# Graph aggregation in plain fp32, another spread of blocks and combined groups, two sorted rows per partition

## The diff under test

- The aggregation multiplies `xn` and the transposed adjacency in plain fp32, eight products per group; the split copies of both are gone. ScalarE writes the high part of `agg` from the accumulator, VectorE takes the low part from the accumulator, and then ScalarE copies `agg` itself.
- `Plan` gives iteration 32, which has no graph group, a weight of 2 (`FREE`) when the blocks of a chunk are spread: 5, 5, 5, 4, 4, 8 for the fourth chunk.
- One group is combined per iteration before iteration 27, two from there to 32, three later; the last iteration is 39. Groups are combined between blocks, and the store of a group stands between blocks too.
- A block's 256 sorted rows lie two consecutive rows per partition.

```diff
@@ -21,7 +21,9 @@
 BS = 256
 SCATTER_GROUPS = 3
 TAIL_BLOCKS = 8
-TAIL_COMBINE = 2
+TAIL_COMBINE = 3
+LATE = 5
+FREE = 2
 
 
 class Plan:
...
@@ -63,8 +65,12 @@
             later = [a for a in self.avail if a > it]
             if it > NG:
                 k = min(left, TAIL_BLOCKS)
+            elif later:
+
+                room = [1 if i < NG else FREE for i in range(it, later[0])]
+                k = -(-left * room[0] // sum(room))
             else:
-                k = -(-left // (later[0] - it)) if later else left
+                k = left
             self.run[it] = list(range(n, n + k))
             for m in range(n, n + k):
                 self.it_of[m] = it
...
@@ -76,7 +82,7 @@
             it = max(it, self.it_of[n0 + nb - 1] + 1)
             g = g0
             while g < g0 + ng:
-                k = 1 if it <= NG else TAIL_COMBINE
+                k = 1 if it < NG - LATE else 2 if it <= NG else TAIL_COMBINE
                 self.combine.setdefault(it, [])
                 k = max(0, min(k - len(self.combine[it]), g0 + ng - g))
                 self.combine[it] += list(range(g, g + k))
...
@@ -86,6 +92,19 @@
         self.iterations = max(self.combine) + 1
 
         assert [g for i in sorted(self.combine) for g in self.combine[i]] == list(range(NG))
+
+    def units(self, it):
+
+        u = [g * 4 + b for g in self.at(self.combine, it) for b in range(4)]
+        front = 2 if it < self.NG else 0
+        front, u = u[:front], u[front:]
+        among = []
+        blocks = len(self.at(self.run, it))
+        for k in range(blocks):
+            now = -(-len(u) // (blocks - k)) if k else 0
+            among.append(u[:now])
+            u = u[now:]
+        return front, among, u
 
     def row_of(self, n):
 
...
@@ -233,8 +252,7 @@
         adj_in = sb("adj_in", [P, 2, GB, N])
         xn = sb("xn", [P, GB, D])
         quad = xn[:, :, :].rearrange("p b d -> p (b d)").rearrange("p (k t) -> p k t", k=KC)
-        xn_hi, xn_lo = sb("xn_hi", [P, GB, D], F32R), sb("xn_lo", [P, GB, D], F32R)
-        adjT_hi, adjT_lo = sb("adjT_hi", [P, GB, N], F32R), sb("adjT_lo", [P, GB, N], F32R)
+        adjT = sb("adjT", [P, GB, N])
         agg = sb("agg", [P, KC, T])
         agg_hi, agg_lo = sb("agg_hi", [P, KC, T], F32R), sb("agg_lo", [P, KC, T], F32R)
         y = sb("y", [P, NA, T])
...
@@ -356,7 +374,8 @@
         def block_rows(dram, n):
             c = plan.chunk_of[n]
             k = plan.row_of(n) - plan.chunks[c][2]
-            return dram[c % 2][k * BS:(k + 1) * BS, :].rearrange("(t p) d -> p t d", p=P)
+
+            return dram[c % 2][k * BS:(k + 1) * BS, :].rearrange("(p t) d -> p t d", p=P)
 
         def burst(it):
 
...
@@ -507,11 +538,9 @@
                     sp.dma_start(xn2_dram[q], xn2[:, :, :].rearrange("p b d -> p (b d)")).then_inc(S["norm_out"], 16)
                     sp.wait_ge(S["res"], GB * (q + 1))
                     sp.dma_start(x2_dram[q], x2[:, :, :].rearrange("p b d -> p (b d)")).then_inc(S["res_out"], 16)
-                for g in plan.at(plan.combine, it):
-                    if g >= 2:
-                        sp.wait_ge(S[f"out{g % 2}"], 16 * (g // 2))
-                    sp.wait_ge(S["res_out"], 16 * (g + 1))
-                    sp.dma_start(res[:, g % 2, :, :], x2_dram[g].rearrange("p (b d) -> p b d", b=GB)).then_inc(S[f"res{g % 2}"], 16)
+                combined = plan.at(plan.combine, it)
+                for g in combined[:2]:
+                    load_res(g)
                 for n in plan.rows_first(it):
                     chunk_rows(n)
                     load_rows(n)
...
@@ -710,6 +745,9 @@
 
                 def copy_agg(c):
                     act.wait_ge(S["agg"], K(n, c))
+                    act.activation(agg_hi[:, c, :], X[c][:, :], ACT.Copy).then_inc(S["agg_hi"], 1)
+
+                    act.wait_ge(S["agg_lo"], K(n, c))
                     act.activation(agg[:, c, :], X[c][:, :], ACT.Copy).then_inc(S["agg_sb"], 1)
 
                 def copy_xT(c):
...
@@ -727,7 +765,7 @@
                     act.wait_ge(S["adjT"], n + 1)
                     if n >= 1:
                         act.wait_ge(S["agg"], K(n - 1, KC - 1))
-                    act.activation(adjT_hi[:, :, :].rearrange("p b n -> p (b n)"), X[0][:, :], ACT.Copy).then_inc(S["adj_hi"], 1)
+                    act.activation(adjT[:, :, :].rearrange("p b n -> p (b n)"), X[0][:, :], ACT.Copy).then_inc(S["adj_sb"], 1)
                 if gnn:
                     silu(1)
                     high(1)
...
@@ -736,11 +774,6 @@
                 if gnn:
                     silu(2)
                     high(2)
-                if nxt:
-                    act.wait_ge(S["xn"], GB * (n + 1))
-                    if n >= 1:
-                        act.wait_ge(S["agg"], K(n - 1, KC - 1))
-                    act.activation(xn_hi[:, :, :], xn[:, :, :], ACT.Copy).then_inc(S["xn_hi"], 1)
                 if gnn:
                     silu(3)
                     high(3)
...
@@ -986,6 +1019,7 @@
             def square_form(n):
                 for c in range(KC):
                     dve.wait_ge(S["V"], K(n, c))
+                    dve.wait_ge(S["agg_sb"], K(n, c))
                     dve.scalar_tensor_tensor(out=quad[:, c, :], in0=X[c][:, :], scalar=c2_col[:, c:c + 1], in1=agg[:, c, :],
                                              op0=ALU.add, op1=ALU.mult).then_inc(S["P"], 1)
 
...
@@ -1040,10 +1074,6 @@
                     sum_stats(q)
                 if gnn:
                     low(0)
-                if nxt:
-                    dve.wait_ge(S["adj_hi"], n + 1)
-                    dve.tensor_tensor(adjT_lo[:, :, :].rearrange("p b n -> p (b n)"), X[0][:, :],
-                                      adjT_hi[:, :, :].rearrange("p b n -> p (b n)").bitcast(F32), ALU.subtract).then_inc(S["adj_lo"], 1)
                 if gnn:
                     scaled(2)
                     low(1)
...
@@ -1080,9 +1110,6 @@
                 if placed is not None:
                     place_slots(placed, 1)
                     place_slots(placed, 2)
-                if nxt:
-                    dve.wait_ge(S["xn_hi"], n + 1)
-                    dve.tensor_tensor(xn_lo[:, :, :], xn[:, :, :], xn_hi[:, :, :].bitcast(F32), ALU.subtract).then_inc(S["xn_lo"], 1)
                 if gnn:
                     scaled(5)
                     low(4)
...
@@ -1105,25 +1132,19 @@
                     scaled(7)
                 if routed is not None:
                     route(routed, 1)
-                units = [u for k in plan.at(plan.combine, it) for u in range(k * GB, (k + 1) * GB)]
+                front, among, rest = plan.units(it)
                 if gnn:
                     low(6)
-                    for u in units[:2]:
+                    for u in front:
                         combine(u)
-                    units = units[2:]
                 if routed is not None:
                     route(routed, 2)
                 if gnn:
                     low(7)
                 if nxt:
                     for c in range(KC):
-                        dve.wait_ge(S["agg_sb"], K(n, c))
-                        if n >= 1 and c == 0:
-                            dve.wait_ge(S["hid"], J(n - 1, NJ - 1))
-                            dve.wait_ge(S["V"], 2 * n)
-                        dve.tensor_copy(agg_hi[:, c, :], agg[:, c, :]).then_inc(S["agg_hi"], 1)
                         dve.wait_ge(S["agg_hi"], K(n, c))
-                        dve.tensor_tensor(agg_lo[:, c, :], agg[:, c, :], agg_hi[:, c, :].bitcast(F32), ALU.subtract).then_inc(S["agg_lo"], 1)
+                        dve.tensor_tensor(agg_lo[:, c, :], X[c][:, :], agg_hi[:, c, :].bitcast(F32), ALU.subtract).then_inc(S["agg_lo"], 1)
                         if c == 0 and n + 1 < NG:
                             row_stats(n + 1)
                 for m in plan.turned_first(it)[:1]:
...
@@ -1156,11 +1177,9 @@
                         rms_diagonal(n)
                     if k == 1 and gnn and burst(it):
                         sum_stats(it)
-                    if k >= 1:
-                        for u in units[:1]:
-                            combine(u)
-                        units = units[1:]
-                for u in units:
+                    for u in among[k]:
+                        combine(u)
+                for u in rest:
                     combine(u)
                 if placed is not None:
                     place_slots(placed, 6)
...
@@ -1305,15 +1324,17 @@
                             pe.wait_ge(S["rb"], g + 1)
                     cs = slice(c * P, (c + 1) * P)
                     for b in range(GB):
-                        mm = three(X[c][:, b * N:(b + 1) * N], xn_hi[:, b, cs], xn_lo[:, b, cs], adjT_hi[:, b, :], adjT_lo[:, b, :], True, True)
+                        mm = pe.matmul(X[c][:, b * N:(b + 1) * N], xn[:, b, cs], adjT[:, b, :], start=True, stop=True, skip_group_check=True)
                     mm.then_inc(S["agg"], 1)
 
```

(41 more changed lines are left out.)

## The computation

```python
xn  = layernorm(x)                                        # [128,128,256]
agg = eps * xn + einsum('bnm,bmd->bnd', adj, xn)
h   = silu(rmsnorm(agg @ W1 + b1) * rms_w)                # 256 -> 1024
x   = x + h @ W2 + b2                                     # 1024 -> 256
t   = layernorm(x)                                        # 16384 tokens
p   = softmax(t @ router.T); top 2 of 8 experts, weights renormalized
y   = t + sum over the two of weight * (gelu(t @ w1[e] + b1[e]) @ w2[e] + b2[e])
out = x + y
```

## Where the time went without the edit

| | before |
|---|---|
| time, median of 3 | 2040.68 us (2038.07 to 2040.87) |
| profiled execution | 2041.02 us, its span 2039.3 us |
| TensorE busy | 1746.8 us, 86% |
| VectorE busy | 1385.0 us, 68% |
| ScalarE busy | 900.2 us, 44% |
| GpSimd busy | 752.2 us, 37% |
| DMA packets | 233488, 359.77 MB, 176 GB/s |
| packets under 2 KB | 185312 |

### Profiler output for the unedited kernel

How to read it: one execution, slowest core, us unless ns; L and a number is a source line. 1 busy time by engine, 2 the same in 40 slices (tenths; PEclk the granted TensorE clock), 3 DMA queues, 4 the chain that set the end, 5 groups by cost and what they waited for, 6 DMA issues and landing times. The chain is left out here.

```text
span 2039.3 us, 34882 instructions
## 1 busy us (share of the span) xinstructions
PE 1746.8 (86%) x12007; PEld 1585.7 (78%) x12007; DVE 1385.0 (68%) x3047; ACT 900.2 (44%) x1489; POOL 752.2 (37%) x689
## 2 busy tenths in 40 slices
PE   5989898879999999999889999899999996478860
PEld 4767777768998888888878888888888886467760
DVE  3777677766777767777777777787777776265453
ACT  1444343335554545554444555444455553244430
POOL 1221121661111652333476222266422237472246
PEclk7998999999999999999999999999999998698995
DMA  5343523344333556444566544555644467698886
GB/s 194 108 172 135 174 90 103 131 146 151 112 135 126 180 174 196 161 130 152 192 231 211 161 136 139 174 173 205 224 148 151 135 215 268 212 295 263 274 289 193
DMA packets 233488, 359.77 MB, mean 176 GB/s; under 512 B 20528, under 2 KB 185312, under 8 KB 233184
## 3 DMA queue, kind: packets, MB, share of 16 engines
q1 hardware_dynamic: 208496, 290.37, 43.1%
q0 software_dynamic: 24576, 67.14, 9.9%
q10 hardware_dynamic: 240, 0.03, 0.0%
HBM read 344.88 MB, written 154.14 MB: 245 GB/s over the span
## 5 line engine op out<-in xcount | busy, mean ns | idle before, releaser
L614 POOL DMA_INDIRECT late<-ys,slot x256 | 261.1, 1020 | 193.5 <-issue 88.1
L1209 PE MATMUL O<-W_hi,act_hi 128*128 128x256 f32 x1024 | 305.8, 299 | 13.8 <-DVE act_lo L1026 13.4
L600 POOL DMA_INDIRECT xs<-late,slot x256 | 259.1, 1012 | 126.5 <-issue 74.1
L1210 PE MATMUL O<-W_lo,act_hi 128*128 128x256 f32 x1024 | 292.5, 286 | 0.0
L1211 PE MATMUL O<-W_hi,act_lo 128*128 128x256 f32 x1024 | 292.1, 285 | 0.0
L774 ACT ACTIVATE gelu<-F,b_of 128x256 f32<-128x256 f32 x340 | 142.9, 471 | 333.5 <-PE F L1211 302.1
L1026 DVE TENSOR_TENSOR act_lo<-y,act_hi 128x512 fp32r<-128x512 f32 x256 | 189.2, 739 | 132.3 <-ACT act_hi L709 130.2
L1144 DVE TENSOR_TENSOR gelu_lo<-gelu,gelu_hi 128x512 fp32r<-128x512 f32 x170 | 117.4, 691 | 202.9 <-ACT gelu_hi L779 202.7
L1209 PE MATMUL F<-bT_hi,w_in 128*128 128x256 f32 x680 | 216.8, 319 | 42.9 <-DMA w_in<-w1d 42.2
L703 ACT ACTIVATE y<-y,cols 128x512 f32<-128x512 f32 x256 | 184.0, 719 | 149.5 <-DVE y L1021 148.7
L1209 PE MATMUL A<-agg_hi,W_hi 128*128 128x512 f32 x512 | 218.0, 426 | 27.5 <-DVE y L1021 26.0
(11 more groups left out here) (173 smaller groups left out, 4346.8 us busy)
## 6 DMA issues: line engine op xcount, KB each, us to landing
w_in<-w1d SPq DMA_DIRECT2D x170, 512.0 KB
w_in<-w2d SPq DMA_DIRECT2D x170, 512.0 KB
xb<-xs SPq DMA_DIRECT2D x170, 256.0 KB, 3.6
ys<-late SPq DMA_DIRECT2D x170, 256.0 KB, 3.6
b_in<-b2d SPq DMA_DIRECT2D x170, 128.0 KB
x_in<-in_x_dram SPq DMA_DIRECT2D x32, 512.0 KB, 5.6
xn2d<-xn SPq DMA_DIRECT2D x32, 512.0 KB, 3.1
x2d<-x SPq DMA_DIRECT2D x32, 512.0 KB, 3.4
```

The lines of the kernel that those rows point to most:

```text
L600: pool.indirect_dma_start(xs_dram[c % 2], bass.IndirectOffsetOnAxis(ap=slot[:, c % 3, t, k:k + 1], axis=0), xst[:, g % 3, b, :], None).the ...
L614: pool.indirect_dma_start(yg[:, u % 4, k, :], None, ys_dram[c % 2], bass.IndirectOffsetOnAxis(ap=slot[:, c % 3, (g - g0) * GB + b, k:k + 1 ...
L1209: pe.matmul(dst, hi, m_hi, start=start, stop=False, skip_group_check=True)
L1210: pe.matmul(dst, hi, m_lo, start=False, stop=False, skip_group_check=True)
```

## Timing with the edit

Change in run time: -3.0%.

| | after |
|---|---|
| time, median | 1976.52 us (1972.13 to 1986.25) |
| before, timed beside it | 2040.16 us (2038.07 to 2040.87) |
| ratio after / before | 0.9696, 95% interval 0.9658 to 0.9735 |
| profiled execution | 1978.9 us, its span 1977.2 us |
| VectorE busy | 1342.5 us, 68% |

The change is 64 us faster. TensorE's timeline of the kernel after answers the earlier trace rows; columns as there. The first of each pair of lines is half an aggregation, the second what TensorE does next; the last line is the first block of the fifth chunk.

What follows compares the result with a forecast made beforehand. It took TensorE to bound the middle, and chains through GpSimd and the transfers to bound the tail. Its sum was 2041 - 18 - 17 - 14 - 20 - 5 + 8, given as 1977 us, 8 in 10 between 1950 and 2004.

Steps and rivals of the forecast that it cites:

- Shorter products on TensorE: Middle, aggregation: eight plain products take 1.95 us a group instead of 2.58; 20 us saved, about 18 reach the end.
- the feared 3.9: Middle: plain products cost 3.9 us a group, adding 42 us; with bunched combining about 2070 us; slower given 0.05.
- The vanished split copies: Middle: VectorE's other vanished splits lie mostly beside the path; no separate gain was counted for them.
- ScalarE writing the high part: Middle, between aggregation and agg_lo: VectorE loses two 0.446 us casts; 17 us of TensorE's 33.1 us wait goes.
- Start of the fifth chunk: Tail, start: three blocks move into iteration 32 and eight queued gathers go, shortening TensorE's 24.04 us stop; 14 us gained.
- The end: After the last block: three groups combined per iteration leave only two groups instead of four; 20 us less.
- Two rows per partition: Block loads and stores: descriptors halve where transfers are busy; 5 us gained.
- The bunched combining: Iteration 33: 24 gathers and 16 scatters meet and hold VectorE, and so TensorE; some 8 us lost.

## Looking back

### Why the prediction was right in its sum and wrong in its parts

The forecast was 1977 us and 1976.5 us were measured, but its terms are not the ones that made it, and as written they add up to 1975. The main cause is the aggregation's change, alone 1975.5 us (ratio 0.9678). In it, plain products and vanished split copies together gave some 36 us (ratio 0.9825), where plain products with the copies left in gave nothing (ratio 1.004); the shorter way from the aggregation to `agg_lo`, the low part of its result, gave the other 29.5 us.

- **Shorter products on TensorE, forecast 18 us gained: wrong.** The price was mis-sized on the safe side (1.62 us a group instead of 1.95, and not the feared 3.9), but with the plain products alone the kernel took 2046.7 us, ratio 1.004. The step that failed is the one from the saving to the time: 18 of the 20 us were to reach the end because "TensorE bounds the middle". At 1.62 us a group the products take 31 us less in all, but behind the aggregation TensorE waits for VectorE's `agg_lo`, and that wait rose from 39.5 to 58.5 us; its whole idle time rose by 12.7 us, and some 23 us, by difference, went back into products at a lower granted clock (0.929 instead of 0.941 in the profiled executions).
- **The vanished split copies, VectorE's put "mostly beside the path" and ScalarE's copy not named: wrong.** Without the copy of `xn` on ScalarE (34 us busy) and the low parts of `xn` and the adjacency on VectorE (62 us), the kernel with plain products fell from 2046.7 to 2005.0 us, ratio 0.9825, some 44 us by the ratios. The reason is only argued: VectorE and ScalarE hand each group's eight activations back and forth in program order, so an instruction between two of them can delay those that follow. Yet on TensorE only 7.1 us of the gain are less idle time; 33.1 us are the same products in less busy time, at a mean granted clock of 0.946 instead of 0.929. Which of the two comes first stays open. Split products can't be had without these copies: plain fp32 pays because it needs none. This was measured with `agg` split as before, one order of undoing; another could share the gain out otherwise.
- **ScalarE writing the high part, forecast 17 us: right mechanism, too small.** Put back to the old split of `agg`, the kernel with the aggregation changed took 2005.0 instead of 1975.5 us: 29.5 us, and TensorE's wait for `agg_lo` is 26.1 us longer (59.1 against 33.0). The forecast took the wait from the kernel before; with the products shorter and the copies gone, more of it had come to lie there.
- **Start of the fifth chunk, forecast 14 us: the stop shrank, the time was not won.** TensorE's stop fell from 24.04 to 8.03 us. But from iteration 27 to block 124 the full change needs 322.8 us and the aggregation alone, with the old plan, 323.0 us. What the earlier rows bring, iterations 27 to 29 lose, with two groups combined in each: with one group combined there they took 161.1 us instead of 178.7, but the way to block 124 grew by 11.8 us.
- **The end, forecast 20 us: 11.5.** From the last block to the end it is 43.3 us instead of 54.8; two groups are left instead of four, but before that GpSimd's gathers wait 12.8 us for the last block's store.
- **Two rows per partition, forecast 5 us: none seen** (alone 2042.1 us, ratio 0.9999, 0.9975 to 1.0023, which leaves room for 5 us at most).
- **The bunched combining, forecast 8 us lost: about 20.** From block 124 to 169 the full change needs 240.8 us, the aggregation alone 220.7. The gathers of two more groups fall into that stretch, those that left the end. VectorE's wait for gathered rows in that stretch (us, times, longest), first the full change, then the aggregation alone:

```profile
DVE late L867 <- DMA late<-ys,slot: 51.4, 22, 11.5
```

```profile
DVE late L831 <- DMA late<-ys,slot: 19.0, 4, 9.7
```

Combining stands between blocks in VectorE's order, so while it waits for a gather its work on the next block waits too. TensorE then stands still ahead of the products that read the gelu. In the list of its waits, `issue` is time in which it waited for nothing that the profile shows (us, times, longest), again the full change first:

```profile
PE A L1228 <- issue: 20.0, 7, 5.9
```

```profile
PE A L1195 <- issue: 2.6, 2, 2.1
```

In all, TensorE is idle 10 us more in that stretch and busy 10 us more with the same 1258 records, at a granted clock of 0.88 instead of 0.92. That the wait for gathers makes both is read from the two traces and was not tried by itself.

So the aggregation gave 66 us (1 - 0.9678 of 2040) instead of 35, and plan and layout nothing instead of 31: the two errors cancelled, and that the sum came out is luck. The plan alone took 2047.6 us, ratio 1.0025 (0.9997 to 1.0053), and what it gained before the fifth chunk and at the end it gave back in iterations 27 to 29 (17.5 us) and in the blocks from the fifth chunk on (13.8 us). In its sum the prediction had only 8 us of such a loss.

### What to carry to other kernels

A saving on an engine that is busy 86% of the time still may not reach the end: before pricing it, look at who waits at the next hand-over, and whether the engine that is waited for was itself waiting or working through its own order. Compare busy time and granted clock too, not only waits: here 31 us saved on TensorE left its busy time 8 us shorter. Instructions in a chain that two engines pass back and forth can cost time though neither engine is busy throughout: here 96 us of copies on VectorE (busy 68%) and ScalarE (44%) came to some 44 us. When a change moves work between stretches, compare each stretch's length against a kernel that has only the rest of the change, since the stops that it closes may have been paid for elsewhere.

### What the runs showed of the hardware

VectorE and GpSimd got into each other's way once the copies were gone. `act_lo` is VectorE's low part of an activation. GpSimd adds a bias to `x_in` in each group. In the timelines, first before, then after (start us, duration us):

```profile
265.69 1.06 ACT L743 ACTIVATE xn_hi<-xn 128x1024 fp32r<-128x1024 f32 x1 [2.05 <-DVE xn L1070]
265.74 2.40 POOL L629 TENSOR_TENSOR x_in<-x_in,b_row 128x1024 f32<-128x1024 f32 x1 [6.56 <-DVE xn L1070]
268.06 0.69 DVE L1026 TENSOR_TENSOR act_lo<-y,act_hi 128x512 fp32r<-128x512 f32 x1 [1.74 <-ACT act_hi L709]
```

```profile
239.12 2.40 POOL L664 TENSOR_TENSOR x_in<-x_in,b_row 128x1024 f32<-128x1024 f32 x1 [5.84 <-DVE xn L1100]
239.62 2.45 DVE L1060 TENSOR_TENSOR act_lo<-y,act_hi 128x512 fp32r<-128x512 f32 x1
```

Before, `act_lo` waited there for ScalarE, which was busy with the copy of `xn`, and started when GpSimd was done. After, it is ready while GpSimd still runs, and takes 2.45 us instead of 0.69, ending 0.55 us after GpSimd does. The mean of `act_lo` over the execution rose from 739 to 924 ns, 47 us of VectorE's time in 256 of them (189.2 to 236.5 us busy). With plain products and the copies left in it is 739 ns, and with the copies gone too 897 ns, so it came with their going. The Trainium skill, page "SBUF — State Buffer", section "Who interferes with whom", says that a VectorE instruction with two SBUF inputs contends with a GpSimd instruction that reads SBUF, and that the order of issue decides which one is blocked; this trace agrees, with 2.45 us against 0.69 for the later one. What this collision costs the kernel was not tried.

Eight plain fp32 products of 128 columns (two records each) took 0.10 us per record, 24 split products 0.11 us each: at this size the split saved TensorE nothing. The Trainium skill, page "FP8 and Floating Point Precision", section "TensorE Precision Notes", says that true fp32 takes four passes through the array; the trace shows two records per product and not the passes.
